# A destination segment sum with four message buffers, its PSUM partial sums emptied by ScalarE and added by GpSimd

## The diff under test

The destination passes get four message buffers (the two new ones in `parts`) and four key buffers, and the loop of SyncE, ScalarE and TensorE takes four chunks a turn. VectorE no longer reads the sums out of PSUM. ScalarE copies the 384 columns of a chunk from PSUM to SBUF (KEPT), and GpSimd adds the three parts in two additions of 128 x 128 f32, the second of which writes GR. TensorE's next use of the PSUM bank waits for ScalarE's copy, ScalarE's for GpSimd's last addition of two chunks earlier.

```diff
--- before.py
+++ after.py
@@ -41,6 +41,8 @@
 UG = 4
 NCH = NG // GC
 CPAIRS = NCH // 2
+DEEP = 4
+QUADS = NCH // DEEP
 NSUB = NG * P
...
+        KEPT = [TA[:, h * 384:(h + 1) * 384] for h in range(2)]
+        PARTSUM = [TA[:, 768 + h * GC * F:768 + (h + 1) * GC * F].rearrange("p (g f) -> p g f", g=GC) for h in range(2)]
...
-        MS = [hots[:, 2048 + h * 768:2048 + (h + 1) * 768].bitcast(BF16) for h in range(2)]
-        KC = [hots[:, 3584 + h * 32:3584 + (h + 1) * 32] for h in range(2)]
+        MS = [t[:, o + h * 768:o + (h + 1) * 768].bitcast(BF16) for t, o in ((hots, 2048), (parts, 0)) for h in range(2)]
+        KC = [hots[:, 3584 + h * 32:3584 + (h + 1) * 32] for h in range(DEEP)]
...
             def dest_pass(n):
-                def pair(t, first):
-                    for h in range(2):
-                        k = t * 2 + h
+                def quad(t, first):
+                    for b in range(DEEP):
+                        k = t * DEEP + b
                         if not first:
-                            hold(sp, "sp", dst_summed, 2 * k - 2 + n * 2 * NCH)
-                        sp.dma_start(MS[h].rearrange("p (g x) -> p g x", g=GC),
-                                     msgs[bass.ds(k, 1), :, :, :].rearrange("a p g x -> p (a g) x")).then_inc(ms_in[h], 16)
+                            hold(sp, "sp", dst_summed, 2 * k - 6 + n * 2 * NCH)
+                        sp.dma_start(MS[b].rearrange("p (g x) -> p g x", g=GC),
+                                     msgs[bass.ds(k, 1), :, :, :].rearrange("a p g x -> p (a g) x")).then_inc(ms_in[b], 16)
                         if n == 0:
-                            sp.dma_start(KC[h].rearrange("p (g q) -> p g q", g=GC),
-                                         key4[bass.ds(k, 1), :, :, :].rearrange("a p g q -> p (a g) q")).then_inc(ms_in[h], 16)
+                            sp.dma_start(KC[b].rearrange("p (g q) -> p g q", g=GC),
+                                         key4[bass.ds(k, 1), :, :, :].rearrange("a p g q -> p (a g) q")).then_inc(ms_in[b], 16)
...
-                loop_pairs(sp, pair, end=CPAIRS)
+                loop_pairs(sp, quad, end=QUADS)
...
+            def dest_sums(n):
+
+                def pair(t, first):
+                    for h in range(2):
+                        k = t * 2 + h
+                        kept = KEPT[h].rearrange("p (g a f) -> p g a f", a=3, f=F)
+                        hold(pool, "pool", sums_moved, k + (1 + n * NCH))
+                        nc.gpsimd.tensor_tensor(PARTSUM[h], kept[:, :, 0, :], kept[:, :, 1, :], ALU.add).then_inc(parts_added, 1)
+                        hold(pool, "pool", parts_added, k + (1 + n * NCH))
+                        nc.gpsimd.tensor_tensor(GR[:, bass.ds(k * GC, GC), :], PARTSUM[h], kept[:, :, 2, :], ALU.add).then_inc(sums_kept, 1)
+
+                loop_pairs(pool, pair, end=CPAIRS)
+
             for n in range(len(NAMES)):
                 source_pass(n)
+                dest_sums(n)
 
 
...
+            def keep(n, k, h, first):
+
+                hold(act, "act", dst_summed, k * 2 + (2 + n * 2 * NCH))
+                if not first:
+                    hold(act, "act", sums_kept, k + (n * NCH - 1))
+                nc.scalar.copy(KEPT[h], psM[:, h * 512:h * 512 + GC * W3]).then_inc(sums_moved, 1)
+
             def dest_keys(n):
 
-                def pair(t, first):
-                    for h in range(2):
-                        k = t * 2 + h
+                def quad(t, first):
+                    for b in range(DEEP):
+                        k, h = t * DEEP + b, b % 2
                         sl = bass.ds(k * GC * Q, GC * Q)
                         if n == 0:
-                            hold(act, "act", ms_in[h], t * 32 + 32)
-                            nc.scalar.copy(DKB[:, sl], KC[h]).then_inc(keys_cast, 1)
+                            hold(act, "act", ms_in[b], t * 32 + 32)
+                            nc.scalar.copy(DKB[:, sl], KC[b]).then_inc(keys_cast, 1)
                             hold(act, "act", keys_cast, k + 1)
-                        if not (first and n == 0):
+                        if not (first and n == 0 and b < 2):
                             hold(act, "act", dst_hot, k * 2 + (n * 2 * NCH - 2))
                         nc.scalar.copy(KD[h][:, :, :], doubled(DKB[:, sl], GC * Q)).then_inc(keys_doubled, 1)
-
-                loop_pairs(act, pair, end=CPAIRS)
+                        if not (first and b == 0):
+                            keep(n, k - 1, 1 - h, first and n == 0 and b < 3)
+
+                loop_pairs(act, quad, end=QUADS)
+                keep(n, NCH - 1, 1, False)
 
...
             def dest_pass(n):
                 per = 32 if n == 0 else 16
-                base = 0 if n == 0 else 32 * CPAIRS + (n - 1) * 16 * CPAIRS
-
-                def pair(t, first):
-                    for h in range(2):
-                        k = t * 2 + (h + n * NCH)
+                base = 0 if n == 0 else 32 * QUADS + (n - 1) * 16 * QUADS
+
+                def quad(t, first):
+                    for b in range(DEEP):
+                        h = b % 2
+                        k = t * DEEP + (b + n * NCH)
                         for s in range(2):
                             hold(pe, "pe", dst_hot, k * 2 + s + 1)
                             if s == 0:
-                                hold(pe, "pe", ms_in[h], t * per + (per + base))
-                                if not (first and n == 0):
-                                    hold(pe, "pe", sums_kept, k - 1)
+                                hold(pe, "pe", ms_in[b], t * per + (per + base))
+                                if not (first and n == 0 and b < 2):
+                                    hold(pe, "pe", sums_moved, k - 1)
                             for g in range(UG):
                                 for q in range(Q):
                                     c = (g * Q + q) * P
                                     m = ((s * UG + g) * Q + q) * W3
                                     last = mm(psM[:, h * 512 + (s * UG + g) * W3:h * 512 + (s * UG + g + 1) * W3],
-                                              D[s][:, c:c + P], MS[h][:, m:m + W3], start=(q == 0), stop=(q == Q - 1))
+                                              D[s][:, c:c + P], MS[b][:, m:m + W3], start=(q == 0), stop=(q == Q - 1))
                             last.then_inc(dst_summed, 1)
 
-                loop_pairs(pe, pair, end=CPAIRS)
+                loop_pairs(pe, quad, end=QUADS)
 
...
 
-                def keep(k, h):
-                    hold(dve, "dve", dst_summed, k * 2 + (2 + n * 2 * NCH))
-                    v.tensor_reduce(GR[:, bass.ds(k * GC, GC), :], psM[:, h * 512:h * 512 + GC * W3].rearrange("p (g a f) -> p g f a", a=3, f=F),
-                                    AX.X, ALU.add).then_inc(sums_kept, 1)
-
                 def pair(t, first):
                     for h in range(2):
                         k, start = t * 2 + h, first and h == 0
@@ -1904,11 +1930,8 @@
                                 hold(dve, "dve", dst_summed, u - 1)
                             v.tensor_tensor(D[s].rearrange("p (c k t) -> p c k t", c=16, t=2), pair_cols(COL1B, 16, P),
                                             pair_keys(KD[h][:, s * 16:(s + 1) * 16, :], 16, P), ALU.is_equal).then_inc(dst_hot, 1)
-                            if s == 0 and not start:
-                                keep(k - 1, 1 - h)
 
                 loop_pairs(dve, pair, st, end=CPAIRS)
-                keep(NCH - 1, 1)
                 dve.wait_ge(sums_kept, NCH * (n + 1))
                 total(MASKC, GR, F, None, LASTC, AGG3)
 
```

More of the change, by code:

```diff
@@ L330, in gnn_kernel @@
         tables_made = sem("tables_made")
-        st_in, msg_put, ms_in = ([sem(f"{n}{h}") for h in range(2)] for n in ("st_in", "msg_put", "ms_in"))
+        st_in, msg_put = ([sem(f"{n}{h}") for h in range(2)] for n in ("st_in", "msg_put"))
+        ms_in = [sem(f"ms_in{b}") for b in range(DEEP)]
         rows_ready, found, found_read, found_free, index_ready = (
@@ L337, in gnn_kernel @@
         dst_hot, dst_summed, sums_kept = sem("dst_hot"), sem("dst_summed"), sem("sums_kept")
+        sums_moved, parts_added = sem("sums_moved"), sem("parts_added")
         keys_cast, keys_doubled = sem("keys_cast"), sem("keys_doubled")
```

## The program it belongs to

```python
# layer 2, twice (conv1, conv2)
msg = sum over r of where(edge_type == r, x[src] @ W[r], 0)
agg = segment_sum(msg * norm[:, None], dst, n) + x @ root + bias
# layer 3, twice (edge1, edge2)
m = einsum('ei,eio->eo', hx[src], W_edge)
agg = segment_sum(m, dst, n) * inv_deg[:, None]      # then a GRU cell
# layer 4 (sum3)
agg = zeros.at[dst].add(x[src]) * (in_deg ** -0.5)[:, None]
```

## The kernel as it stood

| what | value |
| --- | --- |
| time, median of 3 runs | 20608.74 us (20603.76 to 20608.83) |
| profiled execution, its own time | 20604.68 us |
| its span in the trace | 20602.9 us |
| VectorE busy | 14823.9 us (72%) |
| TensorE matmul busy | 11080.5 us (54%) |
| GpSimd busy | 10000.1 us (49%) |
| ScalarE busy | 4537.3 us (22%) |
| compares of the destination passes (L1905) | 1432.9 us in 1200 instructions |
| additions out of PSUM (L1893) | 600 instructions, median 0.557 us |
| DMA, mean over the span | 87 GB/s |

### One profiled run, no edit

One profiled execution on the slowest core, in us unless ns is written; L12 is line 12 of the kernel. 1 busy time (PEld: TensorE's weight loads), 2 busy tenths in 40 slices (PEclk: granted clock), 3 DMA queues, 4 the chain that ended last, 5 costly groups with the idle time before them and its releaser, 6 DMA issues.

```text
span 20602.9 us, 439900 instructions
## 1 busy us (share of the span) xinstructions
PE 11080.5 (54%) x122242; PEld 7750.5 (38%) x122242; DVE 14823.9 (72%) x23810; ACT 4537.3 (22%) x16527; POOL 10000.1 (49%) x9911
## 2 busy tenths in 40 slices
PE   2634444444456666655553565477776577763224
PEld 1523333333334444435552455333333233332113
DVE  3845555555557777779886898899999899996007
ACT  0000000000023333323331333133331233321331
POOL 0036777777743333327760577055552355541771
PEclk9867676777655555558875888577776788875555
DMA  8001111111123333313334233322224222233444
GB/s 321 18 13 31 31 31 29 31 31 29 29 63 80 78 80 80 80 55 119 118 108 80 98 118 118 99 104 103 107 103 116 79 106 104 105 104 102 141 142 110
DMA packets 1539709, 1797.60 MB, mean 87 GB/s; under 512 B 1066442, under 2 KB 1250554, under 8 KB 1462394
## 3 DMA queue, kind: packets, MB, share of 16 engines
q1 hardware_dynamic: 1218394, 1339.64, 21.5%
q0 software_dynamic: 293936, 297.88, 4.6%
q10 hardware_dynamic: 27120, 157.58, 1.8%
HBM read 1135.91 MB, written 658.41 MB: 87 GB/s over the span
## 4 chain that ended last, share of the span: by engine, by line
issue 30%; POOL 29%; DVE 20%; PE 12%; DMA 3%; DVEq 2%; ACT 2%; ACTq 1%; SPq 0%; POOLq 0%
POOL rec_rows L579 15%; POOL msg_rows L579 12%; DVE NORM L1878 3%; PE psW L1218 3%; DVE hots L1905 3%; PE psM L1259 2%; DMA hots<-msg_rows 2%; DVE AR L1717 1%; PE psW L1115 1%; PE psW L1117 1%; POOL parts L647 1%; PE psW L1100 1%; DVE TA L1871 1%; ACTq L731 1%; DVE TYPB L1878 1%
## 5 line engine op out<-in xcount | busy, mean ns | idle before, releaser
L579 POOL DMA_INDIRECT msg_rows<-parts,DPX x4800 | 4660.9, 971 | 2292.6 <-issue 1394.0
L579 POOL DMA_INDIRECT rec_rows<-big,PUT x3224 | 3178.5, 986 | 1035.6 <-issue 982.6
L1218 PE MATMUL psW<-FW,hids 64*128 64x512 f32 x7680 | 2737.7, 791 | 619.9 <-DVE NORM L1878 447.1
L1905 DVE TENSOR_TENSOR hots<-COL1B,KD 128x2048 bf16<-128x2048 bf16 x1200 | 1432.9, 1219 | 1515.4 <-ACT KD L918 1436.7
L579 POOL DMA_INDIRECT key_rows<-keys,DPX x960 | 1134.8, 1182 | 2156.7 <-DVEq L1750 1928.9
L1871 DVE TENSOR_REDUCE TA<-NORM 128x64 f32<-128x1088 f32 x1440 | 1836.2, 1275 | 0.0
L1878 DVE TENSOR_TENSOR NORM<-psW,AR 128x1024 f32<-128x1024 f32 x1440 | 1744.2, 1216 | 47.0 <-PE psW L1218 35.4
L1192 PE MATMUL psW<-TA,hots 128*128 128x128 bf16 x11520 | 970.2, 252 | 1118.9 <-ACT TA L795 1045.7
L1259 PE MATMUL psM<-hots 128*128 128x48 bf16 x19200 | 958.7, 213 | 1090.8 <-DVE big L1893 537.8
L1037 PE MATMUL psT<-IDENTB,DHB 128*98 128x128 bf16 x3224 | 389.2, 255 | 2100.0 <-DVEq L1641 1985.6
L1850 DVE TENSOR_TENSOR hids<-psW,TB 128x512 f32<-128x512 f32 x1920 | 1302.9, 682 | 261.2 <-PE psW L1192 221.2
(11 more groups left out here) (399 smaller groups left out, 26323.7 us busy)
## 6 DMA issues: line engine op xcount, KB each, us to landing
hots<-hot_rows SPq DMA_DIRECT2D x600, 1024.0 KB
hots<-msg_rows SPq DMA_DIRECT2D x600, 384.0 KB, 3.2
hot_rows<-hots SPq DMA_DIRECT2D x240, 512.0 KB, 4.8
hids<-hid_rows SPq DMA_DIRECT2D x240, 512.0 KB
msg_rows<-parts,DPX POOLq DMA_INDIRECT x4800
rec_rows<-TB ACTq DMA_DIRECT2D x4, 16800.0 KB, 102.4
TB<-rec_rows SPq DMA_DIRECT2D x240, 280.0 KB, 4.4
hid_rows<-hids SPq DMA_DIRECT2D x240, 256.0 KB, 2.5
```

Of the source, the lines that this page charges most:

```text
L579: return nc.gpsimd.indirect_dma_start(out=rows[:, :], out_offset=bass.IndirectOffsetOnAxis(ap=idx, axis=0), in_=slot[:, c * w:(c + 1) * w] ...
L1218: last = mm(psW[g % 2][:, b * 512:(b + 1) * 512], HT2[h][rows, g * P:(g + 1) * P], FW2[rows, :], start=True, stop=True)
L1905: v.tensor_tensor(D[s].rearrange("p (c k t) -> p c k t", c=16, t=2), pair_cols(COL1B, 16, P), pair_keys(KD[h][:, s * 16:(s + 1) * 16, :], ...
```

## Forecast, written ahead of the run

VectorE was taken to bound the later destination passes and key latency pass 0; with VectorE and GpSimd taking turns at 3.1 us a chunk, 160 us gained and 100 us lost net about -55 us: 20555 us, range 20380 to 20720 us.

## Timing with the edit

The kernel now needs 1.1% less time.

The changed kernel takes 20384.69 us (median of 4 runs, 20379.77 to 20389.21) against 20608.79 us before: a ratio of 0.9892, 95% interval 0.9881 to 0.9904, 224 us less.

What follows compares the result with a forecast made beforehand.

Steps and rivals of the forecast that it cites:

- the first destination pass gains: Pass 0, 120 chunks: four buffers hide the wait for keys, 4.44 us a chunk falls by 1.3 us, 160 us gained.
- the other four lose: Passes 1 to 4, bound by VectorE at 2.89 us a chunk: each chunk loses 0.2 us, 100 us in all.
- the price of GpSimd's additions beside VectorE's compares: Destination passes: two additions a chunk, estimated at 0.36 us each, taking turns with the compares over SBUF.
- latency, not load: Pass 0: keys waited for 5.24 us at one cast, DMA engines only 48% busy; four buffers should hide it.
- take turns, 2 x (1.2 + 0.36): Destination passes: VectorE's compares and GpSimd's additions alternate, as both read two SBUF operands; 3.1 us a chunk.
- The case of engines side by side: Destination passes: compares and additions run at once, pitch 2.4 us a chunk, kernel about 20130 us; chance 0.15.

## Afterwards

### Why the prediction was right in direction and four times too small

The kernel became 224 us faster. The forecast was a gain of 54 us, at 20555 us, with a range from 20380 us. The measured 20384.69 us lies 5 us inside that end. No step of the forecast leads to the end of the range, so that it reached far enough is luck. The forecast has two terms: the first destination pass gains, which was right in sign and too small, and the other four lose, which was wrong in sign. Behind both misses stands one step, the price of GpSimd's additions beside VectorE's compares.

**The main cause: four buffers instead of two in the first destination pass.** With the buffers alone, and the additions left on VectorE, the kernel took 20427.84 us against 20628.34 us, 200 us less, where the whole change gave 224 us (each against the kernel before on its own chip). In the traces the first pass became 186 us shorter with the buffers alone and 195.6 us with the whole change. The longer loop that came with them, of four chunks a turn, is not the cause: with it and two buffers the pass still took 4.35 us a chunk. The new message and key buffers were not tried apart. The pass's pitch fell from 4.44 to 2.87 us a chunk, with the additions moved too to 2.78 us. The prediction saw this: a key load waited for 5.24 us with the DMA engines 48% busy is latency, not load, and a deeper prefetch hides it. The runs agree: with four buffers VectorE is 98% busy in that pass. Only the size was off, since the pitch that this pass falls to was taken as 3.1 us. It said 160 us; the pass became 195.6 us shorter.

**The pitch with GpSimd beside VectorE was mis-sized: 3.1 us forecast, 2.78 us measured.** The prediction let GpSimd's additions and VectorE's compares take turns, 2 x (1.2 + 0.36). Taking turns is right. With the additions in place a compare takes 1.41 us in the mean, where it took 1.22 us before, and the two additions 1.25 and 1.12 us, waiting included. With fills that only write in their place, a compare takes 1.22 us. The Trainium skill, "SBUF — State Buffer", section "SBUF: two separate sides", says that a VectorE instruction with two SBUF inputs contends for the shared ports only with a GpSimd instruction that reads SBUF; the fills, which slowed no compare, agree. That it is the reading that counts rests on that section of the Trainium skill, as the fills are also shorter, 0.20 us each. The same section says that the one that comes first keeps the ports for the whole instruction, and there the measurement decides: an addition of 128 x 128 takes 0.455 us alone, but the turn that it takes from a compare is about 0.26 us. Both terms were too large:
- Two compares back to back take 2.36 us, so the second starts 1.14 us behind the first, not 1.2 us.
- An addition's turn was taken as 0.36 us and is about 0.26 us. The pitch of 2.78 us is 0.50 us above the 2 x 1.14 = 2.28 us of the compares, for 256 columns of additions. With the first addition twice as wide it is 3.05 us, 0.77 us above, for 384 columns. That is 2 ns a column both times, or 0.26 us for 128. Where VectorE is still, 128 more columns lengthen an addition by 0.27 us, from 0.455 to 0.725 us. So of an addition's 0.455 us only some 0.26 us come out of the compares' time. The other 0.2 us, its start and end by my estimate, lie beside them.

With these two sizes the sum is 2 x (1.14 + 0.26) = 2.80 us, against 2.78 us measured. The turn is worked out from that pitch, so the check is the wider addition, which pays the same price per column. Once in four chunks VectorE also waits 0.2 us for TensorE; these 0.05 us a chunk are counted in the turn here.

**So the sign of the other four passes was wrong.** The prediction had them lose 0.2 us a chunk, 100 us in all, since 3.1 is above 2.89. At 2.78 us they gain 0.11 us a chunk, 53 us over 480 chunks, and between their first and last compares they became 51 us shorter. Each also pays for a new tail, in which VectorE waits 3.04 us for the last copy and additions; the tails cost 6 us and the source passes between them 6 us, so 38 us are left. With the additions moved and two buffers kept, the kernel took 20593.83 us against 20628.34 us, a gain of 34.5 us: that move is worth little. It took 2.89 - 2.28 = 0.61 us a chunk off VectorE, which is what the addition cost it beyond two compares back to back, and gave back 0.50 us through GpSimd's turns.

**The case of engines side by side was priced wrongly too.** It was given as 2.4 us a chunk and 20130 us. With fills that read nothing in place of the additions, which come close to it, the pitch was 2.67 us and the kernel took 20291.99 us in one run, against 20628.34 us before on that chip. The step left out is the next limit, which lies 0.3 us above the 2.4 us: by the timeline of that run VectorE waits 0.26 or 0.46 us a chunk until TensorE has read one of the two 0/1 matrices. A kernel with three of them was not run.

### What to carry to other kernels

A loop whose transfers wait while the DMA engines are half idle wants more buffers, and its gain can be read from the pitch of the same loop where it does not wait: here (4.44 - 2.89) x 120 = 186 us, which is what the first pass gained with the buffers alone. Work moved from VectorE to GpSimd is not free for VectorE when both read SBUF: count the columns of GpSimd's additions and add their transfer time to VectorE's instructions, here about 2 ns a column, and compare that with what was taken away. Before pricing the best case, go round every buffer's loop once; here, by the timeline, the two matrix buffers keep the pitch above 2.6 us even where GpSimd costs VectorE nothing.

### What the runs showed of the hardware

GpSimd's scatters far ahead of the destination passes became slower in all three kernels whose GpSimd also has the additions. The 3224 scatters to `rec_rows` took 3178.5 us before and 3194.6 us after, the 960 to `key_rows` 1134.8 and 1146.0 us, in the median 0.970 us for one in place of 0.958 us. With the additions and two buffers they took 3196.1 and 1146.1 us, and with the wider addition 3195.0 and 1147.1 us. In the kernel with fills they took 3177.3 and 1133.7 us, and with the additions on VectorE 3178.9 and 1133.5 us. The 4800 scatters to `msg_rows` changed less: 4660.9 us before and 4670.1 us after, with medians of 0.958 and 0.959 us.

```profile
L585 POOL DMA_INDIRECT rec_rows<-big,PUT x3224: 965/970/1451, 1617.3 to 5793.1; - x190
L585 POOL DMA_INDIRECT key_rows<-keys,DPX x960: 965/970/1885, 5817.7 to 9084.1; - x192
```

This is from the view of one line of the changed kernel (least, median and longest time in ns, first and last start). The 27 us fit the later start of the first destination pass, 12.8 us, in sign and order, as some of it may hide behind other engines. With the additions and two buffers, and with the wider addition, the first compare started at 10766.0 and 10767.1 us; on the same chip it started at 10734.2 us with the additions on VectorE and at 10741.2 us with the fills, 25 to 33 us earlier. Why they are slower was not tried and stays open.
